# Another order of VectorE's work in a graph-attention kernel: biasing a tile around the low half of the tile before

### What is the reference?

```python
# x: (2048, 256); adj: (2048, 2048), mostly zero
def attention(x, adj, Wq, Wk, Wv, Wout):          # called with layernorm(x)
    q = (x @ Wq).reshape(h, n, d)                 # k and v likewise; h = 8, n = 2048, d = 256
    a = jnp.einsum('hnd,hmd->hnm', q, k) * scale
    a = a + adj + adj
    mask = adj == 0.0
    a = jnp.where(mask, -1000000.0, a)
    a = jax.nn.softmax(a, axis=-1)
    a = jnp.where(mask, 0.0, a)
    out = jnp.einsum('hnm,hmd->hnd', a, v)
    return out.transpose(1, 0, 2).reshape(n, h * d) @ Wout

x = x + attention(layernorm(x), adj, Wq, Wk, Wv, Wout)
x = x + experts(layernorm(x))                     # gate on the mean row, top 2 of 8
```

### What was edited?

On VectorE the low half of tile i-1 moves between the two bias halves of tile i, and the rows, the scale and the mask move behind the second half; the mask made there is that of tile i+2 in the buffer that was just read, where before it was that of tile i+1. A head's first two tiles are biased before the first low half. TensorE's wait ahead of the projections that write an output bank asks for one row fewer in the first of the two.

```diff
-                pe.wait_ge(rows_added, h * NT + OUT_BANKS)
+                pe.wait_ge(rows_added, h * NT + (OUT_BANKS - 1 + k2))
...
-                def bias_row(i, par):
+                def bias_row(i, par, between=None):
                     bias_half(0, par, 2 * ub + 2 * i, bias_there(i, par))
+                    if between:
+                        between()
                     bias_half(1, par, 2 * ub + 2 * i, None)
 
-                def step(i, par, masks=False, done=True, normed=True, used_before=True):
-
-
-
+                def step(i, par, masks=False, done=True, normed=True):
+
+                    bias_row(i, par, lambda: split_probs(1 - par, ub + i - 1))
                     if masks:
-                        mask(i + 1, 1 - par, True)
-                    split_probs(1 - par, ub + i - 1, used_before)
+                        mask(i + 2, par, True)
                     if last and normed:
                         second_norm(i - 4, par)
                     if done:
                         finish(i - 3, 1 - par)
                     row_scale(1 - par, ub + i - 1)
-                    bias_row(i, par)
...
                 bias_row(0, 0)
-                step(1, 1, first, False, False, not first)
+                if first:
+                    mask(2, 0, True)
+                bias_row(1, 1)
+                split_probs(0, ub, not first)
+                if first:
+                    mask(3, 1, True)
+                row_scale(0, ub)
+                bias_row(2, 0, lambda: split_probs(1, ub + 1, not first))
+                if first:
+                    mask(4, 0, True)
+                row_scale(1, ub + 1)
                 if first:
                     dve.wait_ge(rows_loaded, 32)
                     own_wait(dve)
-                step(2, 0, first, False, False, not first)
                 step(3, 1, first, True, False)
                 with dve.Fori(2, NT // 2 - 1) as pair:
                     for k2 in range(2):
                         step(2 * pair + k2, k2, first)
-                step(NT - 2, 0, first)
+                step(NT - 2, 0)
```

### Where does the old version spend its time?

The page is one execution under the profiler, slowest core; times in us unless marked ns, Lnnn a source line. Parts: engine busy times, 40 slices in busy tenths (PEclk is TensorE's granted clock), DMA queues, the critical chain, the costliest instruction groups (busy, mean ns, idle before and its releaser), DMA issues. The chain is left out here.

```text
span 2031.5 us, 38359 instructions
## 1 busy us (share of the span) xinstructions
PE 1900.5 (94%) x13521; PEld 1332.9 (66%) x13521; DVE 1150.9 (57%) x1846; ACT 744.2 (37%) x758; POOL 131.6 (6%) x80
## 2 busy tenths in 40 slices
PE   7788899999899999999999999999999998897999
PEld 6455576667666785668566766678566855564666
DVE  7887754555455554555555545564555545557544
ACT  5322334333333433334333343343333333233322
POOL 1334400000000000000000000000000001112100
PEclk9899999999999999999999999999999999998999
DMA  6788843877188717783477527770878266653000
GB/s 210 247 231 223 226 120 97 194 203 173 36 204 203 198 25 187 190 201 88 124 200 203 140 66 202 189 204 5 206 197 204 54 148 155 155 142 104 12 11 21
DMA packets 569764, 304.54 MB, mean 150 GB/s; under 512 B 535924, under 2 KB 548230, under 8 KB 551302
## 3 DMA queue, kind: packets, MB, share of 16 engines
q1 hardware_dynamic: 569734, 304.15, 58.3%
HBM read 151.01 MB, written 18.87 MB: 84 GB/s over the span
## 5 line engine op out<-in xcount | busy, mean ns | idle before, releaser
L902 DVE TENSOR_TENSOR p_lo<-logits,p_hi 128x2048 f16<-128x2048 f32 x128 | 338.5, 2645 | 503.7 <-ACT logits L715 503.7
L713 ACT ACTIVATE p_hi<-logits,negmax 128x2048 f16<-128x2048 f32 x128 | 256.4, 2003 | 889.4 <-DVE negmax L892 889.4
L496 PE MATMUL psum<-k_mem,q_mem 128*128 128x512 f16 x1024 | 402.8, 393 | 89.0 <-DVE max_a L886 89.0
L557 PE MATMUL psum<-vo,pT_hi 128*128 128x256 f16 x2048 | 455.7, 273 | 5.9 <-DVE rows L918 4.7
L558 PE MATMUL psum<-vo,pT_hi 128*128 128x256 f16 x2048 | 455.7, 273 | 0.0
L497 PE MATMUL psum<-k_mem,q_mem 128*128 128x512 f16 x1024 | 402.3, 393 | 0.0
L498 PE MATMUL psum<-k_mem,q_mem 128*128 128x512 f16 x1024 | 400.8, 391 | 0.0
L715 ACT ACTIVATE logits<-logits,negmax 128x2048 f32<-128x2048 f32 x128 | 254.5, 1988 | 0.0
L496 PEld LDWEIGHTS psum<-k_mem,q_mem 128*128 (+1 forms) x1024 | 102.9, 101 | 216.4 <-issue 107.9
L562 PE MATMUL psum<-vo,pT_lo 128*128 128x256 f16 x2048 | 244.5, 273 | 0.0
L557 PEld LDWEIGHTS psum<-vo,pT_hi 128*128 128x128 f16 x2048 | 200.8, 98 | 41.0 <-issue 6.4
(11 more groups left out here) (114 smaller groups left out, 1838.2 us busy)
## 6 DMA issues: line engine op xcount, KB each, us to landing
bias<-bias_tiles SPq DMA_DIRECT2D x112, 1024.0 KB, 5.1
adj_raw<-in_adj SPq DMA_DIRECT2D x16, 1024.0 KB, 7.8
bias_tiles<-bias SPq DMA_DIRECT2D x16, 1024.0 KB, 5.9
x_raw<-in_x SPq DMA_DIRECT2D x8, 256.0 KB, 3.0
rows<-in_x SPq DMA_DIRECT2D x2, 1024.0 KB, 7.8
pT_hi<-p_hi SPq DMA_TRANSPOSE x128, 4.9
pT_lo<-p_lo SPq DMA_TRANSPOSE x128, 4.3
logits<-in_L_ffn_w SPq DMA_DIRECT2D x8, 256.0 KB, 3.9
```

The lines of the kernel that those rows point to most:

```text
L496: nc.tensor.matmul(o, a_hi, b_hi, start=first, stop=False)
L557: nc.tensor.matmul(o, pT_hi[:, par, t], vo[:, t, 0], start=(t == 0), stop=False)
L713: nc.scalar.activation(p_hi[:, par], logits[:, par], ACT.Exp, bias=negmax[:, par:par + 1], scale=1.0).then_inc(p_hi_ready, 1)
L902: nc.vector.tensor_tensor(p_lo[:, par], logits[:, par], p_hi[:, par], ALU.subtract).then_inc(p_lo_ready, 1)
```

### How long did it take before?

| what | us |
|---|---|
| time, median of 3 runs (lowest, highest) | 2033.04 (2032.8, 2034.44) |
| the profiled execution's own time / its span | 2034.1 / 2031.5 |
| PE busy / DVE busy / ACT busy / POOL busy | 1900.5 / 1150.9 / 744.2 / 131.6 |
| mean granted clock of PE | 0.974 |
| one exponential (L713, L715), mean | 2.003, 1.988 |
| low half (L902), mean; alone in a middle head | 2.645; 2.29 |
| one bias half (L886), mean, first and second | 1.225, 1.284 |
| GpSimd's addition in the first head (L429), mean of 16 | 5.534 |
| mask in the first head (L926) | 2.03 |
| scores, start of one product to the next, middle head | 0.2155 |
| weighing, start of one product to the next, middle head | 0.109 |
| VectorE, first bias half to the next tile's, middle head | 10.3 |

### Faster or slower?

The edit saved 6.1% of the run time.

The kernel after takes 1909.03 us (median; 1907.3 to 1909.06) beside 2033.37 us for the kernel before on the same chip: a ratio of 0.9386, 95% interval 0.937 to 0.9402. The forecast was 1916 us.

The account below looks back on a forecast made before the run. The prediction took TensorE to bound the kernel; gains of 52 (six middle heads), 27 (first head) and 40 us (last head) sum to 119 us, giving 1914, stated as 1916 us for some new wait at heads' starts, between 1893 and 1948.

Parts of the forecast that it names:

- In a middle head once under way the new order can bring nothing: Middle heads past their start: TensorE works without a gap, 10.4 us a tile against VectorE's 10.3, so no gain.
- Six middle heads, 52 us forecast: Heads' starts: 5.0 us wait and 2.6 us half clock vanish, 7.6 us a head; weaker projection wait gives 1.1 more.
- The last head, 40 us forecast: Last head: period falls from 13.0 to TensorE's 10.4 us, 2.6 us over 12 tiles, plus start and projection.
- The first head, 27 us forecast: First head: first bias half and row work leave the loop, about 2 us over 13 tiles, plus part of the start.
- The feared damage: Low half behind first bias half reaches TensorE late through its transpose, some 1 us on 128 tiles, ending at 2042 us.

### Why was the prediction right?

**The main cause.** The forecast was 1916 us, and the kernel takes 1909.03 us beside 2033.37. TensorE had been kept waiting by VectorE, whose next piece of work was the low half of the probabilities (the subtraction of the two exponentials), and which so stood waiting for ScalarE's exponentials of one tile while the scores of the next lay ready and held the PSUM banks; in the first head GpSimd's addition held VectorE up besides. The new order does the bias work first. TensorE had waited 89.0 us for a bias half: 35.4 us in the first head, 34.6 us at the starts of the seven others, 19.0 us in the rest of the last. Now it waits 7.5 us. Its idle time fell from 131.0 to 44.0 us, and its busy time from 1900.5 to 1862.5 us; these two make up the 125.0 us between the spans. The busy time fell with the clock: it was at half (1.2 GHz, not 2.4) for 105.8 us of the span before and is for 20.5 us now, and half of the difference, 42.7 us, is what the same products would save if all of that time had fallen on them. Once the first head is over, TensorE shows no wait until the last head's end.

**"In a middle head once under way the new order can bring nothing": not right, and the total did not show it.** The forecast put VectorE's round there at 10.3 us, under TensorE's 10.4. It was 10.3 us for one tile near the head's start and the last; for the ten or so between it was 10.61 us on average, over TensorE's 10.42. TensorE did not wait for it because the stall and the half clock at the head's start had put it behind by more than these ten tiles catch up, 0.2 us each. With the first two tiles biased first and nothing else changed, that slack is gone, and the trace shows TensorE 0.16 to 0.22 us late at seven tiles of a middle head and waiting 0.4 us more at the head's end.

**Six middle heads, 52 us forecast, 52.5 us measured.** The forecast took 5.0 us of waiting and 2.6 us of half clock for each head's start and 1.1 us for the weaker wait. The size was right; the sharing out was too simple. Biasing the first two tiles first, alone, gave 31.6 us in these heads (5.3 each, not 7.6). Putting TensorE's old, stronger wait back into the kernel after cost 7.7 us (1.3 each). The remaining 2.2 us a head come from the row work behind the bias (adding a finished tile to its rows, and the scale; in the last head also statistics and normalising), which takes VectorE's round out of the way: without it the forecast 7.6 us a start could not have been had. That this came with the same change, without a place in the sum, is luck. Much of a start's gain also comes without biasing two tiles first: with the low half between the bias halves from tile 1 on, the stall at the start is 2.0 us instead of 5.0, and the kernel took 1925.8 us.

**The last head, 40 us forecast, 40.2 us measured.** Its period fell from 13.0 to 10.42 us, as forecast, since normalising and statistics now run under the exponentials. VectorE's work in a round was put at 8.9 us; the trace before has 8.5 us (the round of 13.0 less 4.45 of waiting), which changes nothing in the sum. With only the first two tiles moved up, this head gained 4.8 us. What does it is the place of the row work: with the low half put back in front of both bias halves and the row work left behind them, this stretch took 354.7 us, against 355.6 with the full change and 395.8 before.

**The first head, 27 us forecast, 31.0 us measured.** (The 1.3 us ahead of the head lie within the spread of that stretch between kernels that are the same there.) The forecast saw a loop of mask, GpSimd's addition, low half and bias, from which the first bias half and the row work leave. That is so. The period is now 2.03 (mask) + 5.54 (addition) + 2.15 (to the low half's end) + about 1.5 (second bias half), 11.2 us, against 13.6 on average before. The forecast took 2 us off a tile, and it was 2.4 us. With the addition cut to 64 of 2048 columns the low half takes 2.29 us on every tile; the first head then took 221.5 us instead of 230.8 in the new order, and 220.0 instead of 261.8 in the old. What the forecast missed is that who starts first decides. With only the first two tiles moved up and the old order kept, the low half started 0.16 us ahead of the addition, ran at 2.28 us, and made the addition 7.5 us long. The first head was then 226.3 us, 35.5 us shorter than before and 4.5 us shorter than with the whole change. So in this head most of the old cost was the stall at its start and an unlucky phase, and the new order is not the best cure for it.

**The feared damage, a low half that reaches TensorE late by 1 us on each tile, did not come.** The low half's transpose takes 4.3 us in both kernels, and TensorE waited for one once, 2.1 us, in the first head. The transposed low half lands 8.2 us before TensorE's first product with it in a middle head under way, and 3.1 us before it in the first head (medians). Only at a head's first tile is it tight: it lands 0.14 us before, and that product starts some 0.2 us late.

**What is not settled:** why, with only the first two tiles moved up, the mask came to wait 2.6 to 3.9 us for the matrix's load, where the kernel before at 13.6 us a tile did not: in the rounds compared, a load landed 6.4 us ahead of its mask there and 0.02 us ahead of it here. The shorter period is the likely reason, and no run took it apart. Whether that start with the old order of steps in the first head alone, and the new order in the other heads, would give the 4.5 us was not tried, nor whether the phase found there holds with other sizes.

### What carries over to other kernels?

In an engine's program order, put first whatever frees the buffer that the limiting engine waits for, and put work that only needs doing once per round (row sums, statistics, masks for later) behind it, where it runs under another engine's latency; the exact place of the one long operation between them mattered nothing here in seven heads, and 14.3 us in the first, where it collides with GpSimd. Add up a loop over all engines in it, stage by stage, and compare it with the limiting engine's own round: a loop of 10.61 against 10.42 us can lie hidden behind slack that a stall elsewhere has made. Where an operation is longer in one stage than in the rest (5.3 against 2.3 us), look at what GpSimd does at the time before blaming the order.

### What did the runs show of the hardware?

- A VectorE operation with two SBUF tensors (the low half) and a GpSimd operation with two SBUF tensors (the addition) took as long together as if they had run one after the other: the second to start ended later by nearly the first's rest. Starting 2.3 us after the addition, the low half took 5.3 us instead of 2.29, and 0.14 us after it, 7.5 us; whenever the addition was first, the low half ended 2.15 us after it. Starting 0.16 us ahead of the addition, it took 2.28 us and the addition 7.5 instead of 5.5. The profile counts all of this as busy time, not as waiting. A bias half (one input in PSUM, one in SBUF) took its 1.23 us during the addition, and the row update its 0.47 us. The Trainium skill, page "SBUF — State Buffer", section "Who interferes with whom", says the same: an instruction with two SBUF inputs contends with a GpSimd one that reads SBUF, one with at most one SBUF input does not, outside the modes that use two ports, and issue order decides who is blocked. The traces here agree, with the numbers above.
- The same wait does not always bring the half clock on, and a short one can: with the low half between the bias halves from tile 1 on, the wait of 1.8 to 2.0 us at a head's start was followed by 3.4 us at 1.2 GHz in two of seven heads, and there the head was 1.6 to 1.7 us longer.
- In the kernel before, a 5.0 us wait at a head's start came with 3.4 to 6.8 us at half clock, of which 2.7 to 5.9 us lay behind the wait, where score products started 0.43 us apart instead of 0.2155.
